# Two buffers for normalised rows, a decay ring of five, the shift on GpSimd, and 128-row dt and rm matmuls in a macaron block

## What was changed

- `normed` has two buffers; a normalisation waits for the transposes of the last but one.
- The ring of decays has five pieces (six before).
- `ls` is gone. VectorE makes minus the mean right after bn_aggr (`turned`), and GpSimd multiplies it with rstd right after the power.
- `wdt_t` is split in two tiles of 128 rows filled up with zeros, and `params` is copied in one piece of 112 rows, so `dt` (before: 65 rows) and `rm` (before: 16 rows) are matmuls over 128 rows. C starts at row 64, the row of ones is row 96; b_dt is loaded last.
- The statistics of the first batch run ahead of the value load of the flag and the branch on VectorE.
- All tables of positions have new numbers, and the second batch and the last but one have their own (`SECOND`, `LATE`).

```diff
-DECAYS = 6
+DECAYS = 5
-C_ROW = 96
+C_ROW, ONE_ROW = 64, 96
...
-            table = HEAD if b == 0 and name in HEAD else TAIL if b == B - 1 and name in TAIL else ROW
+        seen, own = {}, {0: HEAD, 1: SECOND, B - 2: LATE, B - 1: TAIL}.get(b, ROW)
+            table = own if name in own else ROW
...
             elif kind == "lx":
-                self.was[ev] = last.get("T")
+                self.was[ev] = ("T",) + rows[-2][1:] + (EH - 1,) if len(rows) >= 2 else None
+                rows.append(ev)
...
-        normed = sb("normed", [P, TJ, E])
+        normed = [sb(f"normed{i}", [P, TJ, E]) for i in range(2)]
-        wdt_t = sb("wdt_t", [P, E])
+        wdt_t, wrm_t = sb("wdt_t", [P, E]), sb("wrm_t", [P, E])
...
-                    pe.matmul(dst[:], wdt_t[0:R + 1, h * P:(h + 1) * P], params[0:R + 1, c * CH:(c + 1) * CH],
+                    pe.matmul(dst[:], wdt_t[:, h * P:(h + 1) * P], params[:, c * CH:(c + 1) * CH],
                               start=True, stop=True).then_inc(done(ev), 1)
...
-                    pe.matmul(dst[:], wdt_t[C_ROW:C_ROW + N, h * P:(h + 1) * P],
-                              params[C_ROW:C_ROW + N, c * CH:(c + 1) * CH],
+                    pe.matmul(dst[:], wrm_t[:, h * P:(h + 1) * P], params[:, c * CH:(c + 1) * CH],
                               start=True, stop=True).then_inc(done(ev), 1)
...
-                    nc.scalar.activation(params[C_ROW:C_ROW + N, t], bank(job)[C_ROW:C_ROW + N, :], ACT.Copy)
-                    nc.scalar.activation(params[0:R, t], bank(job)[0:R, :], ACT.Copy).then_inc(freed(job), 1)
+                    nc.scalar.activation(params[0:PROWS, t], bank(job)[0:PROWS, :], ACT.Copy).then_inc(freed(job), 1)
...
                     nc.gpsimd.tensor_tensor(r, r, minus_half[:], ALU.pow).then_inc(S["rstd"], 1)
+                    wait(pool, "rstd", ev)
+                    wait(pool, "turned", ("ln",) + ev[1:])
+                    nc.gpsimd.tensor_tensor(shift[:, slot, :], shift[:, slot, :], r, ALU.mult).then_inc(S["shift"], 1)
...
+                    last.then_inc(S["meanvar"], 1)
+                    wait(dve, "meanvar", ev)
+                    nc.vector.tensor_scalar(shift[:, slot, :], meanvar[:, slot, :, 0], -1.0, None,
+                                            ALU.mult).then_inc(S["turned"], 1)
+
+            for ev in K.order:
+                if ev[0] in ("sj", "ln") and ev[1:3] == (1, 0):
+                    norm(ev)
             dve.wait_ge(s_turned, 1)
...
             n_tiny = dve.value_load(flag[0:1, 0:1])
...
-                    elif kind == "ls":
-                        slot = K.at["shift", ev][1] % 2
-                        wait(dve, "rstd", ("lr",) + ev[1:])
-                        nc.vector.scalar_tensor_tensor(shift[:, slot, :], meanvar[:, slot, :, 0], -1.0, rstd[:, slot, :],
-                                                       ALU.mult, ALU.mult).then_inc(S["shift"], 1)
```

More of the change, by code:

```diff
@@ L64 @@
 OUT_SCALE = 1.0 / Q
-C_ROW = 96
+C_ROW, ONE_ROW = 64, 96
 PROWS = C_ROW + N
 ROW = {
[65 rows of a table removed]
[L143 to L158, removed]
[60 rows of a table added]
+    "gate": [16.544, 32.078],
+    "scan": [0.504, 1.361, 2.526, 3.752, 5.498, 6.205, 7.401, 7.829, 8.288, 8.362, 10.978, 11.932, 12.421, 13.894,
+        14.707, 15.875, 17.525, 18.176, 19.163, 19.719, 20.883, 20.935, 21.525, 22.808, 23.09, 24.046, 25.017, 26.57,
+        28.047, 29.408, 30.422, 31.11],
+    "cm": [0.759, 1.83, 3.331, 4.683, 5.8, 6.715, 7.635, 7.929, 8.298, 10.313, 11.312, 12.348, 12.538, 14.022,
+        15.544, 16.523, 17.83, 18.627, 19.673, 20.532, 20.913, 21.019, 22.331, 22.869, 23.291, 24.12, 25.247, 26.683,
+        28.322, 29.701, 30.615, 31.865],
+    "bc": [-0.157, 0.327, 2.338, 2.983, 4.803, 4.944, 5.386, 5.962, 6.139, 6.68, 7.244, 9.007, 9.512, 9.708, 10.456,
+        11.152, 11.393, 12.335, 13.856, 17.169, 17.356, 17.602, 18.19, 18.933, 20.883, 20.978, 22.186, 23.01, 23.761,
+        24.252, 26.4, 28.089],
+    "ex": [-0.389, 0.474, 0.604, 1.075, 3.836, 4.299, 4.365, 5.573, 7.531, 7.647, 7.77, 7.805, 7.839, 12.861, 13.013,
+        13.313, 13.38, 13.696, 14.505, 15.085, 16.079, 19.695, 20.996, 21.455, 21.88, 22.284, 22.593, 23.058, 23.418,
+        23.527, 27.535, 28.905],
+    "op": [36.271, 36.973, 37.729, 39.665],
+    "rc": [35.662, 35.837, 37.781, 38.165],
+    "ra": [33.396, 34.218, 36.898, 42.906],
@@ L159 @@
 }
 HEAD = {
[L162 to L204, removed]
[41 rows of a table added]
+    "gate": [19.463, 32.196],
+    "scan": [-0.76, 1.257, 2.628, 3.754, 4.024, 6.264, 7.087, 7.44, 7.662, 8.099, 10.114, 11.556, 12.57, 13.663,
+        15.758, 16.264, 16.858, 18.569, 19.001, 19.989, 20.66, 21.383, 22.224, 22.668, 24.7, 25.57, 26.276, 26.587,
+        26.922, 30.102, 30.288, 31.288],
@@ new lines @@
+    "cm": [-0.042, 1.352, 3.349, 3.993, 4.623, 6.329, 7.436, 7.455, 7.707, 9.446, 10.819, 11.834, 12.722, 13.804,
+        16.235, 16.344, 17.687, 18.842, 19.264, 20.227, 20.84, 21.469, 22.42, 23.433, 25.427, 25.8, 26.357, 26.786,
+        29.401, 30.179, 30.479, 32.161],
+    "bc": [-15.076, -8.502, -8.196, -4.975, -1.571, -1.441, -1.344, -0.078, 0.625, 2.398, 3.961, 5.119, 5.34, 7.308,
+        7.591, 10.232, 11.298, 12.056, 13.665, 14.018, 14.527, 15.681, 15.913, 16.581, 18.158, 22.984, 24.316,
+        24.853, 26.374, 26.717, 28.36, 31.577],
@@ new lines @@
+    "ex": [0.26, 0.459, 0.932, 1.548, 1.845, 4.094, 4.725, 6.267, 6.308, 6.802, 6.993, 11.174, 12.485, 12.935,
+        13.477, 14.826, 16.497, 17.371, 17.396, 17.409, 18.504, 21.034, 22.326, 23.16, 23.252, 24.217, 25.209,
+        25.309, 26.147, 27.642, 29.029, 29.373],
+}
+SECOND = {
+    "sj1": [-76.446, -66.306, -63.741, -56.871, -48.438, -47.048, -43.945, -40.679],
+    "ln1": [-40.006, -39.787],
+    "lr1": [-38.73, -38.102],
+    "lx1": [-38.901, -37.066],
+    "T1": [-35.114, -29.593],
+    "Te1": [-37.325, -31.235],
+    "Ts1": [-34.644, -28.43],
+    "Tl1": [-35.368, -31.008],
+    "sj2": [-23.577, -23.508, -22.124, -22.04, -16.646, -16.384, -15.639, -14.793],
+    "ln2": [-21.309, -14.351],
+    "lr2": [-22.491, -15.66],
+    "lx2": [-19.036, -13.988],
+    "T2": [-16.845, -12.772],
+    "Te2": [-18.688, -13.47],
+    "ga1": [-33.697, -33.452, -32.433, -30.124, -26.612, -26.233, -27.65, -26.255, -24.211, -23.493, -22.837,
+        -22.188],
+    "si1": [-34.875, -34.298, -34.065, -31.662, -29.361, -28.999, -28.367, -29.305, -24.51, -22.298, -22.487,
+        -22.095],
+    "up1": [-33.284, -28.916, -28.687, -27.929, -27.747, -27.668, -26.198, -24.742, -23.794, -22.879, -22.55,
+        -19.556],
+    "sc1": [-34.092, -30.866, -30.177, -27.991, -24.029, -21.873],
+    "hp1": [-32.649, -31.494, -27.862, -27.819, -23.185, -22.75],
+    "sh1": [-31.186, -30.505, -27.478, -27.372, -22.129, -20.873],
+    "dn1": [-23.737, -23.191, -17.748, -16.383],
+    "rs1": [-23.791, -23.718, -18.855, -16.185],
+    "rp": [-24.527, -24.077, -19.688, -16.175],
+    "pm": [-14.802, -12.273],
+    "pe": [-15.91, -11.265],
+    "cw": [-11.153, -10.462],
+    "cv": [-14.021, -5.538, -8.192, -6.02],
+    "us": [-14.637, -8.681, -7.951, -9.593],
+    "z": [-0.439, 7.728, 1.798, 9.372],
+    "zs": [-5.254, 6.464, 1.909, 8.715],
+    "dt": [-11.68, -11.53, -5.042, -5.25],
+    "da": [-11.158, -10.221, -6.66, -7.616],
+    "dl": [-9.99, -9.094, -6.608, -4.926],
+    "dp": [-8.899, -10.931, -3.231, -2.43],
+    "rm": [-13.981, -7.844, -2.139, 0.249],
+    "ai": [-6.92, -8.123, -4.744, -4.656],
+    "aj": [-6.48, -0.135, -3.521, 0.441],
+    "u0": [-7.89],
+    "dt0": [-0.569],
+}
@@ L205 @@
+LATE = {
[20 rows of a table added]
 }
 TAIL = {
[21 rows of a table removed]
[19 rows of a table added]
+    "gate": [19.664, 34.916],
+    "scan": [0.652, 1.612, 2.857, 3.084, 4.713, 5.849, 7.547, 8.121, 8.29, 9.487, 10.672, 12.706, 13.36, 14.437,
+        15.409, 16.043, 16.382, 17.42, 17.712, 19.223, 19.646, 21.24, 21.815, 22.19, 22.915, 24.32, 24.557, 25.449,
+        26.672, 30.088, 30.325, 31.074],
+    "cm": [0.936, 1.667, 2.972, 4.267, 5.392, 6.811, 7.715, 8.222, 8.95, 9.64, 11.521, 12.718, 13.753, 15.256,
+        15.783, 16.144, 16.733, 17.507, 17.758, 19.225, 20.894, 21.73, 21.951, 22.706, 24.276, 24.321, 25.063,
+        26.245, 28.281, 30.266, 30.751, 34.877],
+    "bc": [0.86, 2.891, 3.29, 3.3, 4.897, 4.98, 5.267, 5.308, 5.514, 6.115, 9.509, 11.036, 11.193, 12.166, 13.477,
+        14.298, 17.343, 17.636, 18.556, 24.331, 24.386, 24.422, 25.358, 26.325, 32.068, 32.727, 33.964, 35.855,
+        36.183, 36.956, 36.999, 41.877],
+    "ex": [-0.314, -0.082, 0.645, 1.517, 3.003, 4.555, 6.315, 7.173, 7.244, 8.422, 8.936, 9.016, 10.755, 10.991,
+        11.638, 11.91, 12.161, 14.318, 16.776, 18.092, 18.299, 18.804, 19.148, 21.04, 21.082, 21.572, 22.13, 23.079,
+        23.946, 23.961, 24.683, 30.556],
+    "op": [23.261, 24.154, 44.889, 46.589],
+    "rc": [22.0, 22.363, 39.816, 46.194],
+    "ra": [21.844, 22.705, 45.325, 56.154],
@@ L252, in row_events @@
                 yield f"sj{f}", ("sj", f, b, c, j)
```

(97 more changed lines are left out.)

## What the kernel has to compute

```python
def ffn(x, wg, wu, wd):                    # weights int32 / 127
    return (silu(x @ wg.T) * (x @ wu.T)) @ wd.T

def attn(x, W_z, W_params, conv_w, W_dt, b_dt, A_log, D, W_out):
    z, params = x @ W_z.T, x @ W_params.T
    dt = softplus(params[..., :64] @ W_dt.T + b_dt)
    u = silu(causal_depthwise_conv(x, conv_w))        # 4 taps
    A = -exp(A_log)
    A_t = exp(dt[..., None] * A)
    B_t = where(abs(A) < 1e-5, dt[..., None], (A_t - 1) / (A + 1e-10))
    h[0] = B_t[:, 0] * u[:, 0];  h[t+1] = A_t[:, t] * h[t] + B_t[:, t] * u[:, t]
    y = einsum('bln,blen->ble', C, h) + u * D         # C = params[..., 80:]
    return (y * silu(z)) @ W_out.T

x = x + 0.5 * ffn(layernorm(x)); x = x + attn(layernorm(x)); x = x + 0.5 * ffn(layernorm(x))
```

## Baseline

| | before |
|---|---|
| time, median of 3 runs | 2379.62 us |
| profiled execution, time / span | 2370.51 / 2368.6 us |
| TensorE (PE) busy | 2228.1 us, 94% |
| TensorE weight loads (PEld) | 1349.8 us, 57% |
| VectorE (DVE) busy | 2213.7 us, 93% |
| ScalarE (ACT) busy | 2066.3 us, 87% |
| GpSimd (POOL) busy | 2063.0 us, 87% |
| mean granted TensorE clock | 0.965 |

### One profiled run, no edit

How to read it: one execution, slowest core, us unless ns; L and a number is a source line. 1 busy time by engine, 2 the same in 40 slices (tenths; PEclk the granted TensorE clock), 3 DMA queues, 4 the chain that set the end, 5 groups by cost and what they waited for, 6 DMA issues and landing times. The chain is left out here.

```text
span 2368.6 us, 28880 instructions
## 1 busy us (share of the span) xinstructions
PE 2228.1 (94%) x9220; PEld 1349.8 (57%) x9220; DVE 2213.7 (93%) x2454; ACT 2066.3 (87%) x2952; POOL 2063.0 (87%) x1286
## 2 busy tenths in 40 slices
PE   6987999999999999999999999999999999999488
PEld 3453656556565655656655565655656565565256
DVE  2499999999999999999999999999999999999992
ACT  4788999999999999989989998998999999898672
POOL 2588999999899999989899998999999999999873
PEclk9997999999999999999999999999999999999789
DMA  2022344444343443434343343444434343433220
GB/s 88 30 78 68 138 134 135 143 134 142 120 149 133 135 142 134 136 126 151 126 140 137 125 151 123 145 138 132 141 134 143 125 152 134 134 125 121 76 72 27
DMA packets 112029, 291.22 MB, mean 123 GB/s; under 512 B 11201, under 2 KB 45314, under 8 KB 111874
## 3 DMA queue, kind: packets, MB, share of 16 engines
q1 hardware_dynamic: 111874, 289.35, 36.6%
HBM read 271.49 MB, written 17.83 MB: 122 GB/s over the span
## 5 line engine op out<-in xcount | busy, mean ns | idle before, releaser
L1016 POOL TENSOR_TENSOR acc<-acc,ring 128x1024 f32<-128x1024 f32 x512 | 1208.7, 2361 | 107.3 <-DVE ring L1206 91.6
L1170 DVE TENSOR_TENSOR_SCAN g_bank<-du_bank,ring 128x1024 f32<-128x1024 f32 (+1 forms) x512 | 1098.7, 2151 | 8.7 <-ACT ring L941 4.5
L691 PE MATMUL work<-wd_t,hid 128*128 128x256 f32 x3072 | 687.9, 382 | 8.7 <-DVE hid L1123 4.1
L1206 DVE SCALAR_TENSOR_TENSOR ring<-g_bank,inv_a,ring 128x1024 f32<-128x1024 f32 (+1 forms) x576 | 661.7, 1154 | 6.6
L691 PEld LDWEIGHTS work<-wd_t,hid 128*128 128x128 f32 x3072 | 585.2, 191 | 107.8 <-issue 16.5
L941 ACT ACTIVATE ring<-dt,a_coef 128x1024 f32<-128x1024 f32 (+1 forms) x576 | 574.0, 1045 | 8.7 <-DVE g_bank L1170 6.4
L759 ACT ACT_TABLE_LOAD x315 | 404.1, 1283 | 5.6
L679 PE MATMUL work<-xt_hi,wg_t 128*128 128x512 f16 x768 | 296.0, 385 | 27.7 <-ACT sil L823 20.0
L679 PE MATMUL work<-xt_hi,wu_t 128*128 128x512 f16 x768 | 303.9, 396 | 8.6 <-ACT sil L823 6.1
L984 POOL TENSOR_TENSOR hid<-hid,sil 128x512 f32<-128x512 f32 x192 | 244.1, 1276 | 69.1 <-ACT hid L831 55.5
L679 PE MATMUL work<-xt_lo,wu_t 128*128 128x512 f16 x768 | 302.7, 394 | 0.0
(11 more groups left out here) (96 smaller groups left out, 2755.4 us busy)
## 6 DMA issues: line engine op xcount, KB each, us to landing
ring<-c_rows SPq DMA_DIRECT2D x448, 512.0 KB, 3.6
ring<-c_rows SPq DMA_DIRECT2D x64, 256.0 KB, 3.1
x_in<-L_attn_x SPq DMA_DIRECT2D x30, 512.0 KB, 4.9
out<-x_fin SPq DMA_DIRECT2D x30, 512.0 KB, 4.5
x_fin<-L_attn_x SPq DMA_DIRECT2D x2, 512.0 KB, 7.0
c_rows<-params SPq DMA_DIRECT2D x32, 32.0 KB, 3.3
out<-x_in SPq DMA_DIRECT2D x2, 512.0 KB, 2.9
ring<-L_ffn_w_gate SPq DMA_DIRECT2D x1, 768.0 KB, 5.7
```

The costliest lines, as they stand in the source:

```text
L691: last = pe.matmul(dst[:, j * E:(j + 1) * E], hid[:, K.unit[f, bt, c, m] % HIDS, t:t + P], wd_t[:, m, :], start=(m == 0), stop=(m == HM - 1))
L1016: nc.gpsimd.tensor_tensor(v, v, shaped(bt, cg[:, K.number[ev[1:]] % TERMS, :]), ALU.add).then_inc(S["summed"], 1)
L1170: scan = nc.vector.tensor_tensor_scan(g, du_h, d_h, first[0], ALU.add, ALU.mult)
L1206: nc.vector.scalar_tensor_tensor(v, g, inv_a[:, h, s:s + 1], c_row, ALU.mult, ALU.mult).then_inc(S["weighted"], 1)
```

## Timing with the edit

New time over old: 0.9968, so close to no change.

The changed kernel takes 2369.6 us (median of 10 runs, 2366.9 to 2373.76) where the kernel before takes 2376.5 us on the same chip (median of 10, 2373.38 to 2382.62). The ratio is 0.9968, with a 95% interval of 0.9958 to 0.9978: faster by 0.3%, 6.9 us. The forecast was 18.6 us.

A forecast was written before the change was run, and what follows sets the result against it. The prediction took TensorE and VectorE to bound the middle together; 2379.6 us less 13 us for the middle and 5 us for the beginning gave 2361 us, between 2332 and 2386 us.

The forecast's parts named there:

- VectorE's saving: Middle of the run: replacing the shift by a negation on VectorE saves it 6 to 40 us, 15 us as middle.
- both must fall, the smaller saving counts: Middle of the run: TensorE and VectorE bound together, so a gain must lower both and the smaller saving counts.
- the beginning: Start of the kernel: running the first statistics ahead of VectorE's 6.4 us standstill should give 5 us.
- TensorE's term: Middle of the run: filled-up dt and rm matmuls take 593 ns each, giving 17.7 us, part of which may not come.
- what the sum took for the middle: Gain entered for the middle of the run, from the TensorE and VectorE savings: 13 us.
- "Nothing" for buffers, ring and tables: Second buffer, ring of five and new tables of positions were given no gain or loss together.
- The way to a slower kernel: Late exponentials for the scans and delayed normalised rows lose 24 us, ending at 2395 us; slower by over 0.3%: chance 0.18.

## Looking back

### Why the prediction was right or wrong

**The main cause.** The change joins two large parts that nearly cancel. Filling the `dt` and `rm` matmuls up to 128 rows made the kernel before 26.4 us faster alone (2351.6 us for 2378.0 us). Splitting the shift into a negation on VectorE and a multiplication on GpSimd cost 21.2 us of it again (2372.8 us). Both together leave 4.8 us of gain (2372.8 us for 2377.6 us, timed side by side). Running the first statistics ahead of the branch is worth 5 to 8 us (2377.3 us without it, 2369.6 us with it). What is left for the second buffer, the ring of five, the single copy of `params` and the new tables together is a loss of 3 to 6 us; that is a difference, not a measurement, and it brings the sum to the measured 6.9 us.

**Direction and size.** Faster was forecast and came, but 18.6 us were forecast (2361 us) and 6.9 us measured (ratio 0.9968), well under half. The range of 2332 to 2386 us held the time.

**The step that failed: VectorE's saving.** The prediction had VectorE save 6 to 40 us, 15 us in its middle, because a negation would take 15 us in all undisturbed and 50 us if held up as the shift was. VectorE saved nothing: the negation took 60.7 us and 3.3 us of waiting where the shift took 49.7 us and 6.0 us, and VectorE's busy time rose from 2213.7 to 2230.9 us. The prediction had seen the reason, that small operations on this engine wait for GpSimd's (the negation takes 0.17 us beside an idle GpSimd and 0.91 us in the mean beside a working one). It set being held as the bad end of a range, and that end at the price of the old shift. But the price is what is left of GpSimd's operation when VectorE's starts, and that changes with the place: the shift took over 0.25 us in 32 of its 96 places, 12 times over 2 us, the negation in 59 of 96, up to 1.50 us. What it would have brought to really take it off VectorE is measured: with the negation on GpSimd the changed kernel takes 2336.5 us, 33.1 us less.

**The rule "both must fall, the smaller saving counts" was wrong.** With the 128 rows alone, VectorE's work stayed as it was (2213.1 us for 2213.7 us) and the time fell by 26.4 us. Two engines that are each busy 98% of a stretch are not idle together: the 22.9 us in ten batches that VectorE stood idle were in good part waits for TensorE (12.9 us), and 14.7 us of them went away. In this kernel a nearly full engine still gained from a faster partner until its own waits were used up; with 8.2 us left its own work set the pace, which is where the split shift hurt. By the prediction's rule a VectorE that saves nothing leaves only the 5 us of the beginning. That this lies near the measured 6.9 us is luck: two parts of 26 and 21 us happened to cancel.

**TensorE's term was mis-sized, and for a wrong reason.** The prediction priced the filled matmuls at 593 ns against 697 and 627 ns, 17.7 us in all. The means came out at 601 and 624 ns in the changed kernel (12.7 us less), and at 635 and 619 ns with the 128 rows alone (8.9 us less). But the 697 ns were no price of a 16-row matmul in that order: at full clock six of them took 3.13 us, exactly as six 128-row ones. They were slow because the granted clock fell to half (1.2 GHz for 2.4) while they ran, six in a row then taking 4.90 us, and the FFN matmuls behind them as well (0.61 us for 0.38 us). With 128 rows this fall is gone from the middle of the run, and a batch takes 138.1 us where it took 139.5 or 140.8, depending on how long its clock had been down. With `rm` alone put back to 16 rows the changed kernel took 2396.9 us. So the part was worth 26.4 us, half as much again as the term, and about twice what the sum took for the middle. The Trainium skill, in "TensorE: Matmul & The Clock Gate", section "What's actually happening", says that the clock is gated by how busy TensorE has recently been. By that rule, the traces agree only in part. They agree where 128-row matmuls lost the clock beside a wait of TensorE of 4.85 us (the rest of the change in the old order). But TensorE was equally busy in the 4 us ahead in the kernel before and in the one with 128 rows (3.01 and 3.04 us), and only the one with few rows lost its clock.

**The beginning was right, perhaps somewhat small.** 5 us were forecast for the early statistics, 5 to 8 us measured.

**"Nothing" for buffers, ring and tables** is near the truth as a sum (3 to 6 us lost) and hides large things that cancel: with the old tables the rest of the change takes 2445.6 us, so the new tables are worth 76 us to it. The way to a slower kernel that the prediction named, late exponentials through a ring of five, is what that run's waits point at (67.4 us for a free piece, 28.3 us with the ring of six and the same split shift). The ring was not tried by itself. The price put on that way does not add up either: 24 us more, less the 5 us of the beginning, is 2399 us and not 2395, and both lie outside the stated range.

### What to carry to other kernels

Before a small VectorE operation is made smaller, look at its shortest and its mean time: where they are far apart beside a busy GpSimd, its size isn't its price. Making it smaller gave nothing here, moving it off VectorE gave 33 us. Read the granted clock beside a matmul that looks slow for its shape; if few rows go with a fallen clock, try filling up to 128 rows with zero weights: it can give more than its own time, since the work behind it also gets its clock back. And when two engines are both nearly full, add up each one's remaining waits for the other before saying that a gain on one of them counts for nothing.

### What was not expected of the hardware

- Rows with zero weights kept the clock up. With six fp32 matmuls of 16 rows and 512 columns, a little behind two of 65 rows, the granted clock was 0.52 in the 4 us that held most of them; with six of 128 rows at the same place it was 1.00. The weights of 112 of the 128 rows are zero; the data that streams through them is not, for the most part. At the same clock both sixes take 3.13 us.
- The time that an operation on 4 numbers per partition takes on VectorE is set by GpSimd: the negation takes 0.17 us beside an idle GpSimd and up to 1.50 us in the changed kernel, and the old shift took up to 2.35 us, about the length of GpSimd's addition into `acc` (2.36 us in the mean). What counts is what is left of GpSimd's operation: with the split shift in the old order, negations that started in the last 0.13 us of one took 0.17 us.
- Statistics that started 7.0 us later at the beginning of a run of 2370 us made it end 5 to 8 us later, although 16 batches of overlapped work lay between.
